# Division, elu, residual sum and normalisation in batches of 7 node groups, two batches ahead of the second dense layer, on GpSimd, ScalarE and VectorE

### Which function is being tuned?

```python
h = jnp.maximum(_layernorm(x, axis=-1), 0.0)
x = x + _L0_gnn_ref(h, ...)        # ends in: h_local = h_local / e_rowsum; return jax.nn.elu(h_local)
h = jnp.maximum(_layernorm(x, axis=-1), 0.0)
x = x + _L1_gnn_ref(h, ...)
# _L1_gnn_ref:
xw = jnp.einsum('ni,rio->rno', x, weight)          # 8 relations
msgs = jax.nn.relu(xw[edge_type, src] + bias)
out = jax.ops.segment_sum(msgs, dst, num_segments=x.shape[0])
```

### Which lines change?

The pass over the batches is spread in another way and interleaved with the dense layer. GpSimd divides, takes max(z, 0) - 1, adds x, adds exp(min(z, 0)) from ScalarE, and later normalises the groups. VectorE takes statistics, variances and scales for one batch of 7 at a time, between the additions of messages. ScalarE computes the exponential part and the square roots of a batch between the relus of messages, and copies the transposed features (with the relu), which VectorE did before. Two batches of new rows and one of normalised ones are made ahead of the first product. The loops of the dense layer on all engines are unrolled, and the pairs of banks are taken in the order 0, 1, 2, 0, 1, 2. `ez` and `xn` lie in another tile.

```diff
@@ -177,7 +178,6 @@
         assert HR * EC + 2 * QB * ROW <= NW * 3 * TS - NW * HALF
         acc = area[:, 0:NW * ACC].rearrange("p (w c) -> p w c", c=ACC)
         rinv = sb("rinv", [P, NW])
-        ez = area[:, NW * ACC:NW * ACC + HR * D].rearrange("p (t c) -> p t c", t=HR)
 
 
         wsb = sb("wsb", [P, 2, P])
@@ -195,8 +195,8 @@
         w8_sb = sb("w8_sb", [P, R8, P])
         bias_sb = sb("bias_sb", [P, P])
         wa = sb("wa", [P, 3])
-        xn = area[:, NW * ACC + HR * D:NW * ACC + 2 * HR * D].rearrange("p (t c) -> p t c", t=HR)
-        xn_stats = sb("xn_stats", [P, HR, 6])
+        ez = onehots[:, 0:HR * D].rearrange("p (t c) -> p t c", t=HR)
+        xn = onehots[:, HR * D:2 * HR * D].rearrange("p (t c) -> p t c", t=HR)
         rhs1 = sb("rhs1", [P, TS])
         c_all = sb("c_all", [P, 1])
 
@@ -338,7 +338,7 @@
         z_exp = sem("z_exp")
         z_down = sem("z_down")
         x_new = sem("x_new")
-        x_kept = sem("x_kept")
+        z_up = sem("z_up")
         msg_done = sem("msg_done")
         msg_sum = sem("msg_sum")
         msg_ready = sem("msg_ready")
@@ -638,11 +636,36 @@
 
             pool.wait_ge(rinv_made, 1)
 
-            @turns(pool, NW // HR)
-            def _(i):
-                w = ds(i * HR, HR)
+            def new_rows(i):
+
+                w = slice(i * HR, (i + 1) * HR)
                 nc.gpsimd.tensor_tensor(acc[:, w, 0:D], acc[:, w, 0:D],
                                         rinv[:, w].unsqueeze(2).to_broadcast([P, HR, D]), ALU.mult).then_inc(z_ready, 1)
+                pool.wait_ge(z_ready, i + 1)
+                since(pool, x_new, i)
+                nc.gpsimd.tensor_scalar(xn[:, :, :], acc[:, w, 0:D], 0.0, -1.0, ALU.max, ALU.add).then_inc(z_up, 1)
+                pool.wait_ge(z_up, 2 * i + 1)
+                nc.gpsimd.tensor_tensor(xn[:, :, :], xn[:, :, :], xs[:, w, :], ALU.add).then_inc(z_up, 1)
+                pool.wait_ge(z_exp, i + 1)
+                pool.wait_ge(z_up, 2 * i + 2)
+                nc.gpsimd.tensor_tensor(xs[:, w, :], ez[:, :, :], xn[:, :, :], ALU.add).then_inc(x_new, 1)
+
+            def normal(i):
+
+                pool.wait_ge(ln_ready, i + 2)
+                for n in range(i * HR, (i + 1) * HR):
+                    pool.wait_ge(h_turned, NW + n + 1 - HR)
+                    nc.gpsimd.tensor_scalar(h_t[:, n % HR, :], xs[:, n, :], ln_r[:, n:n + 1], ln_b[:, n:n + 1],
+                                            ALU.mult, ALU.add).then_inc(h_ready, 1)
+
+            new_rows(0)
+            new_rows(1)
+            normal(0)
+            for i in range(TURNS_Z):
+                if i + 2 < TURNS_Z:
+                    new_rows(i + 2)
+                if i + 1 < TURNS_Z:
+                    normal(i + 1)
 
 
             for t in range(HR):
@@ -737,23 +760,23 @@
                                       xs[:, ds(i * HR + t, 1), :].rearrange("p o d -> p (o d)"))
                 link(last)
             steps.end(NW // HR)
-            def variances():
-
-                even_m, even_v, odd_m, odd_v = (stats[:, :, c] for c in (1, 2, 4, 5))
-                link(v.tensor_tensor(ln_d[:, :], even_m, odd_m, ALU.subtract))
-                link(v.tensor_tensor(ln_m[:, :], even_m, odd_m, ALU.add))
-                link(v.tensor_tensor(ln_v[:, :], even_v, odd_v, ALU.add))
-                link(v.scalar_tensor_tensor(ln_d[:, :], ln_d[:, :], 0.25, ln_d[:, :], ALU.mult, ALU.mult))
-                link(v.scalar_tensor_tensor(ln_v[:, :], ln_v[:, :], 1.0 / D, ln_d[:, :], ALU.mult, ALU.add))
-                v.tensor_scalar(ln_v[:, :], ln_v[:, :], 1e-5, None, ALU.add).then_inc(var_ready, 1)
-
-            def scales(n):
+            def variances(w):
+
+                even_m, even_v, odd_m, odd_v = (stats[:, w, c] for c in (1, 2, 4, 5))
+                link(v.tensor_tensor(ln_d[:, w], even_m, odd_m, ALU.subtract))
+                link(v.tensor_tensor(ln_m[:, w], even_m, odd_m, ALU.add))
+                link(v.tensor_tensor(ln_v[:, w], even_v, odd_v, ALU.add))
+                link(v.scalar_tensor_tensor(ln_d[:, w], ln_d[:, w], 0.25, ln_d[:, w], ALU.mult, ALU.mult))
+                link(v.scalar_tensor_tensor(ln_v[:, w], ln_v[:, w], 1.0 / D, ln_d[:, w], ALU.mult, ALU.add))
+                v.tensor_scalar(ln_v[:, w], ln_v[:, w], 1e-5, None, ALU.add).then_inc(var_ready, 1)
+
+            def scales(n, w):
 
                 dve.wait_ge(std_ready, n)
-                link(v.reciprocal(ln_r[:, :], ln_d[:, :]))
-                v.scalar_tensor_tensor(ln_b[:, :], ln_m[:, :], -0.5, ln_r[:, :], ALU.mult, ALU.mult).then_inc(ln_ready, 1)
-
-            variances()
+                link(v.reciprocal(ln_r[:, w], ln_d[:, w]))
+                v.scalar_tensor_tensor(ln_b[:, w], ln_m[:, w], -0.5, ln_r[:, w], ALU.mult, ALU.mult).then_inc(ln_ready, 1)
+
+            variances(slice(0, NW))
 
             unread = xs[0:KB, :, :].rearrange("p w d -> p (w d)")[:, 0:HALF]
             dve.wait_ge(sums_made, 1)
@@ -937,46 +960,38 @@
             link(v.tensor_scalar(ln_d[:, :], acc[:, :, C_ONE], 0.0, 1e-12, ALU.is_equal, ALU.mult))
             link(v.tensor_tensor(ln_d[:, :], ln_d[:, :], acc[:, :, C_ONE], ALU.add))
             v.reciprocal(rinv[:, :], ln_d[:, :]).then_inc(rinv_made, 1)
-            @turns(dve, NW // HR)
-            def _(i):
-                steps.turn(i, 4)
-                w = ds(i * HR, HR)
-                since(dve, x_kept, i)
-                dve.wait_ge(z_ready, i + 1)
-                link(v.scalar_tensor_tensor(xn[:, :, :], acc[:, w, 0:D], 0.0, xs[:, w, :], ALU.max, ALU.add))
-                dve.wait_ge(z_exp, i + 1)
-                link(v.scalar_tensor_tensor(xn[:, :, :], ez[:, :, :], -1.0, xn[:, :, :], ALU.add, ALU.add))
-                v.sem_inc(x_new, 1)
+            def rows_of(i):
+                return slice(i * HR, (i + 1) * HR)
+
+            def row_stats(i, ts):
+                dve.wait_ge(x_new, i + 1)
+                for t in ts:
+                    last = v.bn_stats(stats[:, i * HR + t, :], xs[:, i * HR + t, :])
+                link(last)
+
+            def messages(n):
+                dve.wait_ge(msg_done, n + 1)
+                since(dve, msg_out[n % HR], 16 * (n // HR))
+                for c in range(2):
+                    half = v.tensor_tensor(
+                        msg_o[:, n % HR, c * 512:(c + 1) * 512].rearrange("p (r d) -> p r d", d=D),
+                        bank[2 + 2 * (n % MSG_PAIRS) + c][:, :].rearrange("p (r d) -> p r d", d=D),
+                        bias_sb[:, :].unsqueeze(1).to_broadcast([P, 4, D]), ALU.add)
+                half.then_inc(msg_sum, 1)
+
+            row_stats(0, range(HR))
+            variances(rows_of(0))
+            scales(2, rows_of(0))
+            for i in range(TURNS_Z):
                 for t in range(HR):
-                    bn = v.bn_stats(xn_stats[:, t, :], xn[:, t, :])
-                link(bn)
-                link(v.tensor_copy(stats[:, w, :], xn_stats[:, :, :]))
-            steps.end(NW // HR)
-            variances()
-            scales(2)
-
-            def copy_features(i, t):
-                dve.wait_ge(h_turned, NW + i * HR + t + 1)
-                v.tensor_copy(hT[:, t, :], bank[t % 2][:, 0:P]).then_inc(hT_ready, 1)
-
-            def messages(i, last=False):
-                for t in range(HR):
-                    if t < HR - 1:
-                        copy_features(i, t + 1)
-                    elif not last:
-                        copy_features(i + 1, 0)
-                    dve.wait_ge(msg_done, i * HR + t + 1)
-                    since(dve, msg_out[t], 16 * i)
-                    for c in range(2):
-                        half = v.tensor_tensor(
-                            msg_o[:, t, c * 512:(c + 1) * 512].rearrange("p (r d) -> p r d", d=D),
-                            bank[2 + 2 * MSG_BANKS[t] + c][:, :].rearrange("p (r d) -> p r d", d=D),
-                            bias_sb[:, :].unsqueeze(1).to_broadcast([P, 4, D]), ALU.add)
-                    half.then_inc(msg_sum, 1)
-
-            copy_features(0, 0)
-            turns(dve, NW // HR - 1)(messages)
-            messages(NW // HR - 1, True)
+                    messages(i * HR + t)
+                    if i + 1 < TURNS_Z:
+                        if t < 3:
+                            row_stats(i + 1, ((0, 1, 2), (3, 4), (5, 6))[t])
+                        elif t == 3:
+                            variances(rows_of(i + 1))
+                        elif t == 4:
+                            scales(i + 3, rows_of(i + 1))
 
 
             @turns(dve, TURNS_C)
@@ -1125,30 +1133,38 @@
             for k in range(REST_B - 3, REST_B):
                 sums_out(TURNS_B, k)
 
-            @turns(act, NW // HR)
-            def _(i):
+            def elu_part(i):
 
                 act.wait_ge(z_ready, i + 1)
                 since(act, x_new, i)
-                s.activation(ez[:, :, :], acc[:, ds(i * HR, HR), 0:D], ACT.Relu, scale=-1.0).then_inc(z_down, 1)
```

(94 more changed lines are left out.)

### What does the profiler show before the change?

One profiled execution on the slowest core, in us unless ns is written; L12 is line 12 of the kernel. 1 busy time (PEld: TensorE's weight loads), 2 busy tenths in 40 slices (PEclk: granted clock), 3 DMA queues, 4 the chain that ended last, 5 costly groups with the idle time before them and its releaser, 6 DMA issues.

```text
span 3023.0 us, 55933 instructions
## 1 busy us (share of the span) xinstructions
PE 1538.5 (51%) x11627; PEld 1227.2 (41%) x11628; DVE 1466.6 (49%) x6743; ACT 689.6 (23%) x1647; POOL 2106.0 (70%) x2276
## 2 busy tenths in 40 slices
PE   3654444444444444388888865744444444444442
PEld 2433233332333323288888762333333333333332
DVE  5832222222222222399999987644444434443442
ACT  5342222222222222244444446500000000000000
POOL 0267777777777777688888880177777777777774
PEclk9875555555555555599999997855555555555555
DMA  3012222222222222244444423522222222222227
GB/s 85 9 42 55 54 55 55 55 53 52 53 54 53 52 53 53 62 123 129 129 129 128 127 89 132 221 55 54 54 55 54 54 55 54 54 55 54 54 54 73
DMA packets 349592, 217.70 MB, mean 72 GB/s; under 512 B 274324, under 2 KB 282852, under 8 KB 349433
## 3 DMA queue, kind: packets, MB, share of 16 engines
q1 hardware_dynamic: 296134, 107.86, 14.8%
q0 software_dynamic: 53424, 109.46, 13.8%
HBM read 133.07 MB, written 87.41 MB: 73 GB/s over the span
## 4 chain that ended last, share of the span: by engine, by line
PE 31%; DVE 25%; issue 24%; DMA 10%; POOL 7%; ACT 2%; DVEq 1%; SPq 1%; POOLq 0%; ACTq 0%
PE bank L1159 28%; DMA rows_d<-area,idx_a 8%; DVE onehots L916 7%; POOL rows_d L589 5%; DVE one_a L906 4%; DVE one_a L887 3%; DVE sc_b L920 3%; PE bank L1235 2%; DVE xs L998 2%; POOL area L657 1%; ACT area L1077 1%; DVE onehots L991 1%; DMA nexthi<-in_dst 1%; DVE onehots L792 1%; DMA area<-msg_d,rec_c 1%
## 5 line engine op out<-in xcount | busy, mean ns | idle before, releaser
L657 POOL DMA_INDIRECT area<-msg_d,rec_c x832 | 788.6, 948 | 393.7 <-issue 252.2
L589 POOL DMA_INDIRECT rows_d<-area,idx_a x832 | 807.8, 971 | 261.3 <-issue 222.5
L1159 PE MATMUL bank<-area,onehots 128*128 128x128 f32 x1664 | 425.9, 438 | 641.5 <-issue 422.2
L1159 PEld LDWEIGHTS bank<-area,onehots 128*128 128x128 f32 x1664 | 370.6, 328 | 697.3 <-issue 500.4
L1159 PE MATMUL bank<-table,oneT_a 128*128 x5448 | 504.9, 244 | 65.1 <-issue 48.9
L1235 PE MATMUL bank<-identb,one_a 128*128 128x128 bf16 x1824 | 203.9, 261 | 631.5 <-DVE one_a L887 526.8
L998 DVE TENSOR_TENSOR xs<-xs,bank 128x128 f32 x832 | 238.4, 287 | 569.6 <-PE bank L1159 479.8
L1159 PEld LDWEIGHTS bank<-table,oneT_a 128*128 128x128 bf16 x5448 | 406.8, 101 | 166.3 <-issue 111.9
L1235 PEld LDWEIGHTS bank<-identb,one_a 128*128 128x128 bf16 x1824 | 127.9, 113 | 696.4 <-DVE one_a L887 557.1
L1064 ACT COPY oneT_a<-bank 128x512 bf16<-128x512 bf16 (+1 forms) x332 | 247.3, 745 | 636.5 <-PE bank L1235 636.3
L893 DVE COPY area<-rec_a 128x8 f32<-128x8 f32 x208 | 35.9, 173 | 720.2 <-DMA rows_d<-area,idx_a 720.1
(11 more groups left out here) (201 smaller groups left out, 1354.8 us busy)
## 6 DMA issues: line engine op xcount, KB each, us to landing
area<-rows_d SPq DMA_DIRECT2D x250, 264.0 KB, 2.8
msg_d<-area SPq DMA_DIRECT2D x49, 512.0 KB, 2.6
rec_a<-rec_d SPq DMA_DIRECT2D x832, 2.5 KB, 1.7
rows_d<-area,idx_a POOLq DMA_INDIRECT x832, 2.3
rec_c<-rec_d SPq DMA_DIRECT2D x832, 2.5 KB
area<-msg_d,rec_c POOLq DMA_INDIRECT x832
out_x<-xs SPq DMA_DIRECT2D x1, 3072.0 KB
rec_d<-area POOLq DMA_DIRECT2D x1, 1562.5 KB, 10.3
```

Of the source, the lines that this page charges most:

```text
L589: nc.gpsimd.indirect_dma_start(out=rows_d[0:E, :], out_offset=bass.IndirectOffsetOnAxis(ap=idx_a[:, k, j:j + 1], axis=0), in_=rows_a[:, k, ...
L657: nc.gpsimd.indirect_dma_start(out=msg_c[:, g, j, :], out_offset=None, in_=msg_d[:, :], in_offset=bass.IndirectOffsetOnAxis(ap=rec_c[:, g, ...
L1159: return t_.matmul(o, l, r, start=start, stop=stop)
```

### How long did it take before?

| | us |
|---|---|
| time before, median of 3 (3026.34 to 3028.11) | 3026.88 |
| the profiled execution, its own time | 3024.74 |
| its span in the profile | 3023.0 |
| busy TensorE matmul / VectorE / ScalarE / GpSimd | 1538.5 / 1466.6 / 689.6 / 2106.0 |
| first division starts / first product starts / last product's sum starts | 1801.73 / 1847.07 / 1939.32 |

### What did the forecast say?

The prediction took TensorE to bound the message stage before the change, and a new loop through ScalarE to slow it after. Its terms, -30 + 24 + 22 = +16 us, gave 3043 us, range 3026 to 3062.

### What happened to the run time?

Run time went up by 0.67%.

| | before | changed |
|---|---|---|
| median, us | 3026.77 | 3047.23 |
| lowest and highest | 3026.34 to 3028.11 | 3045.69 to 3048.91 |
| profiled span | 3023.0 | 3047.2 |
| first division to first product | 45.3 | 20.1 |
| first product to the last product's sum | 92.3 | 137.6 |

The changed kernel is slower: the ratio is 1.0067, with a 95% interval of 1.005 to 1.0084. The way to the first product is 25.3 us shorter (45.34 - 20.08), the message stage 45.3 us longer (137.56 - 92.25). That makes +20.0 us, and the medians differ by 20.5.

What follows compares the result with a forecast made beforehand.

Steps and rivals of the forecast that it cites:

- 30 us saved ahead of the first product: Between first division and first product: 45.3 us shrink to 15, with two batches at four GpSimd passes of 1.69 us each.
- a new loop through ScalarE: Message stage: product, sum, relu, copy, product take 4.75 us for two groups, 2.38 each instead of 1.88; 24 us lost.
- work put into that loop: ScalarE in the message stage: elu pieces 3.2 us in five turns, square roots about 1.5 in six; 25 us, 22 counted.
- the second term: ScalarE's elu pieces and square roots with table loads in the message stage, forecast to cost 22 us.
- The strongest way to the other side: Message stage: ScalarE's elu pieces and table loads fall mostly into its waits, 2.2 us a group; time about 3018 us.

### Why was the prediction right, and which of its terms were off?

The prediction said slower, 3043 us, from three terms: 30 us saved ahead of the first product, 24 us lost to a new loop through ScalarE, 22 us lost to work put into that loop. Measured was 3047.2 us against 3026.8, within the range. The three terms measured -25.3, +23.8 and +21.2 us, together +19.7 where the forecast had +16. The message stage (from the first product to the last product's sum) is where the kernel lost: it grew by 45.3 us, from 92.3 to 137.6, more than the 25.3 us saved ahead of it.

**The main cause: the copy of the transposed features stands behind the previous group's relu on ScalarE.** ScalarE's program has the copy for group n+2, which TensorE needs, behind the relu of group n, and that relu waits for VectorE's sum and so for TensorE's product of group n. In the trace such a copy had its transposed features at 1871.37 and ran at 1873.59, right behind the relu. That closes a loop of 4.62 us over two groups, 2.31 us a group, where TensorE alone takes 1.84. The forecast was a loop of 4.75 us and 1.88 us a group for TensorE alone, both a little long, and 24 us in all. Two runs bear it out from both sides: the kernel before with this copy moved to ScalarE, in that order (and the next turn's normalisation behind it), had a message stage 23.8 us longer (116.1 us) and took 3050.2 us against 3024.4; the changed kernel with the copy one group earlier in ScalarE's order, all engines keeping their work, had a stage 24.8 us shorter (112.8 of 137.6), its products 1.83 us apart wherever no elu part stood, and took 3023.3 us, no different from the kernel before. The 24.8 us are not the loop's price alone, as TensorE's wait behind an elu part also fell, from 3.77 to 2.03 us.

**The second cause: the elu parts of five batches inside that loop.** An elu part is a relu, a load of the exponential's table and an exponential, 3.2 us of ScalarE's time ahead of a copy that TensorE waits for. Forecast were 22 us for elu parts and square roots. With these five left out, in a single run, the stage took 116.4 us, 21.2 less. The two causes add up: 23.8 + 21.2 = 45.0 of the 45.3 us by which the stage grew.

**The composition of the second term was wrong.** The prediction let the square roots and their table loads cost about 1.5 us in each of six turns, and took the clock as full throughout. In the trace the square root and its load did hold up a copy: the load began at 1861.92, and the copy behind it, whose transposed features had been there since 1857.24, ran only at 1863.34. But the copy was done at 1863.60, and TensorE was busy with its previous product until 1863.54, so it cost next to nothing. That product was itself slow, 2.53 us; at 1.98 us it would have ended at 1862.99, and by this estimate TensorE would have waited about 0.6 us. What cost instead was the granted clock: after each elu part TensorE stood 3.77 us, and then two products took 2.53 and 3.00 us in place of 1.88, together 1.8 us a turn, at a mean granted clock of 0.83 and 0.61. Square roots forecast at 9 us that cost almost nothing, and a clock loss of about 9 us in five turns that was not forecast, are errors of like size, and that the term came out near 22 is in part luck.

Switching tables is a part of the second cause. With the exponential replaced by a relu, so that ScalarE kept one table, the stage was 9.3 us shorter in a single run (128.3 us). The Trainium skill, "ScalarE: Activation LUTs", section "Table sets: the hidden batching unit", says to batch calls by table set, all exponentials and then all square roots. The kernel before did so and had one load for the square root here; the changed one had eleven loads between 1790 and 1970 us, 1.283 us each. Its section "What ACT_TABLE_LOAD costs" gives the same 1283 ns and adds a drain of about 1380 ns; no such time stands around the load in this trace, where the relu ahead of it ended at 1858.53, the load began at 1858.55 and the exponential at 1859.85, and the trace decides.

**The gain was mis-sized.** Forecast were 30 us, measured 25.3. The prediction priced each of GpSimd's four passes over a batch by the division, 1.69 us. The division did take 1.69, but the pass max(z, 0) - 1 took 3.23 and the two additions 2.08 and 2.07, so that a batch costs 9.3 us with its hand-overs in place of 6.8, and two lie on the path. The Trainium skill, "GPSIMD Engine Reference", section "3.1 Elementwise — side-by-side cycle accounting", gives about 2.6 cycles an element for an addition of two inputs; by that, as an estimate, 896 elements at the page's 1.2 GHz take 1.94 us, and the trace's 2.07 to 2.08, about 7% more, agrees.

**The strongest way to the other side did not come.** It was that the loop runs at 2.2 us a group and that ScalarE's parts fall into its waits. The loop ran at 2.31, and the parts delayed the products in every one of the five turns.

What stays open: with the copy earlier, the 25.3 us saved ahead of the products should count, but 20.5 us of them were spent in the stage (112.8 against 92.3); of the 4.8 us left the medians show 1.2, within the noise. The trace shows a turn of 16.8 to 17.0 us, in which GpSimd waits 3.5 us for an elu part that ScalarE's program places in the third group, and TensorE waits 2.03 us behind the same elu part and then makes one product in 3.53 us at a granted clock of 0.54. Which of these waits sets the turn, and whether an earlier place of the elu part would turn that into a gain, was not tried.

### What carries over to other kernels?

When work is moved between engines, write down each engine's order and look for a closed loop: add up one way round, hand-overs included, and divide by the number of groups that it spans. If that is above the bottleneck's time for a group, the loop sets the pace though no engine is fully busy, as here with 2.31 us a group (4.62 over two) against 1.84; having the copy made one group further ahead cost no instruction and gave 24.8 us back. Work that overlaps by the engines' totals is only hidden if it is not placed inside such a loop.

### What did the runs show of the hardware?

- A wait of TensorE of 3.77 us, after a stretch at granted clock 1.00, was followed by a mean granted clock of 0.83 and 0.61 and by products of 2.53 and 3.00 us in place of 1.88. In the run without table switches one wait of 2.49 us was followed by products of 1.98 and 1.88 us, and its turn had a clock of 1.00, while another of 2.31 us was followed by one of 2.63 us, in a turn with 0.90. In the run with the copy a group earlier, a wait of 2.03 us was followed by a product of 3.53 us, at a mean granted clock of 0.54. The length of the wait alone does not tell them apart.
- GpSimd's pass with one tensor input and two operations (max, add) took 3.2 us for 896 columns, longer than its additions with two tensor inputs, 2.1 us.
- While a GpSimd addition of 2.1 us ran, VectorE instructions of 7 columns took 1.94 and 2.07 us in place of about 0.2, and each ended within 0.02 us of the addition (1840.46 and 1840.48, 1859.23 and 1859.25). The Trainium skill, "GPSIMD Engine Reference", section "1. Specifications", says that GpSimd and VectorE share their SBUF interfaces and contend for VectorE instructions with two SBUF inputs or in a 2-port mode; the addition with two inputs from SBUF (1.94 us) agrees, and whether the other instruction (2.07 us) ran in such a mode no run here shows.
